# Router logits accumulated by the attentions, layer norm inside the router's block, gathers issued there, normalized rows on ScalarE

## What was changed

Layer norm multiplies by `1/deviation` and the router's weights are linear, so the router's logits can be written as (sum of products with the unnormalized residual) times the new `1/deviation`. The centered router weights `router_c` are appended as 8 columns to the value weights of both attentions, and `out_weight @ router_c` as 8 columns to the output weights. The attentions keep `raw_logits`, the logits of the residual before layer norm; the router multiplies them by `rstd` and adds its bias. The statistics' last part stands in the router's block. ScalarE makes the normalized rows, and the table load is awaited by VectorE only. The first four gathers are issued in the router's block as soon as `src_row` is known; the part that finds the rows stands before the experts' words and the gates. The first router's four groups of weight products follow each other without the router's transposes between them.

```diff
 # prologue, plain attention: columns for the weights (TensorE, VectorE, ScalarE)
+pe.matmul(ps_cols[:, 0:EXPERTS], cst("ones"), router_w[:, :], ...).then_inc(columns_made, 1)
+pe.wait_ge(columns_made, 2); pe.wait_ge(loaded, LOADS * 16)
+pe.matmul(ps_cols[:, EXPERTS:2 * EXPERTS], wo_t[:, 0:P], router_c[:, :], ...)
+pe.matmul(ps_cols[:, 2 * EXPERTS:3 * EXPERTS], wo_t[:, P:P + 1].to_broadcast([P, P]), router_c[:, :], ...)
+dve.scalar_tensor_tensor(out=router_c[:, :], in0=ps_cols[:, 0:EXPERTS], scalar=-1.0 / P, in1=router_w[:, :], ...)
+act.wait_ge(columns_made, 3)
+act.copy(wv_hi[:, P:], router_c[:, :])
+act.copy(wo[:, P:], ps_cols[:, EXPERTS:2 * EXPERTS])
+act.copy(bo_logits[:, :], ps_cols[:, 2 * EXPERTS:3 * EXPERTS])
 # each batch of an attention, VectorE
+def logits_of_x(b):
+    for c in range(CH):
+        dve.scalar_tensor_tensor(out=raw_logits[:, t, :], in0=ps_x[:, (c + 1) * V_COLS - EXPERTS:(c + 1) * V_COLS],
+                                 scalar=scl, in1=bo_logits[:, :], op0=ALU.mult, op1=ALU.add)
 def v(b, p):
     dve.wait_ge(v_done, b + 1)
...
+    logits_of_x(b)
...
     last.then_inc(v_ready, 1)
 # end of a tile
+dve.tensor_tensor(raw_logits[:, n, :], ps_x[:, P:P + EXPERTS], raw_logits[:, n, :], ALU.add)
 dve.tensor_tensor(x_res[:, n, :], ps_x[:, 0:P], x_res[:, n, :], ALU.add).then_inc(res_done, 1)
-pe.matmul(ps_x[:, 0:P], att_t[:, :], wo[:, :], ...)
+pe.matmul(ps_x[:, 0:P + EXPERTS], att_t[:, :], wo[:, :], ...)
 # router, VectorE
-for t in range(TILES):
-    dve.tensor_scalar(xn[:, t, :], x_res[:, t, :], mean_var[:, t, 0:1], rstd[:, t:t + 1], ...).then_inc(xn_ready, 1)
-dve.wait_ge(logits_done, 1)
-then(dve.tensor_tensor(logits[:, :, :], ps_l[:, 0:TILES * EXPERTS]..., rb_wide, ALU.add))
+for t in range(TILES):
+    dve.bn_aggr(mean_var[:, t, :], stats[:, t, :]).then_inc(moments, 1)
+dve.wait_ge(moments, TILES)
+dve.tensor_scalar(rstd[:, :], mean_var[:, :, 1], LN_EPS, None, ALU.add).then_inc(std_in, 1)
+dve.wait_ge(std_out, 1)
+then(dve.reciprocal(rstd[:, :], rstd[:, :]))
+dve.scalar_tensor_tensor(out=minus_mean[:, :], in0=mean_var[:, :, 0], scalar=-1.0, in1=rstd[:, :], ...).then_inc(normalized, 1)
+then(dve.tensor_tensor(logits[:, :, :], raw_logits[:, :, :], wide(rstd[:, :]), ALU.mult))
+then(dve.tensor_tensor(logits[:, :, :], logits[:, :, :], rb_wide, ALU.add))
+dve.wait_ge(tables_in, 16)
...
+dve.wait_ge(found_done, 1)          # this part stood behind the gates
...
+dve.tensor_tensor(src_row[:, :], token[:, :], second[:, :], ALU.subtract).then_inc(src_known, 1)
 # router, ScalarE
+act.wait_ge(std_in, 1)
+act.activation(rstd[:, :], rstd[:, :], ACT.Sqrt).then_inc(std_out, 1)
+act.wait_ge(normalized, 1)
+for t in range(TILES):
+    act.activation(xn[:, t, :], x_res[:, t, :], ACT.Identity, scale=rstd[:, t:t + 1],
+                   bias=minus_mean[:, t:t + 1]).then_inc(xn_ready, 1)
 if beside is not None:
-    beside.keep(act, 0, ps_m[0])
-    beside.keep(act, 1, ps_m[1])
-for q in range(TILES // TPB):       # copies of the transposes, and after them the other two keeps
-    ...
+    for q in range(HEADS // 4):
+        beside.keep(act, q, ps_m[q % 2])
 # router, TensorE: transposes and logits' products gone
 if beside is not None:
+    for q in range(HEADS // 4):
+        beside.products(pe, q, ps_m[q % 2])
 # GpSimd: at the router's end instead of the experts' start
+pool.wait_ge(src_known, 1)
+pool.wait_ge(xn_written, 16 * (TILES // 4))
+for t in range(RING):
+    gather(pool, t)
```

More of the change, by code:

```diff
@@ L101, in behind, with layer_norm_stats @@
     eng.wait_ge(sem, value)
-def layer_norm_stats(nc, sem, x_res, mean_var, stats, rstd, work, sums_ready=True):
+def layer_norm_stats(nc, sem, x_res, mean_var, stats, deviation, rstd, work, sums_ready=True):
     moments, std_in, std_out = sem("moments"), sem("std_in"), sem("std_out")
@@ L123, in _ @@
             dve.wait_ge(std_out, 1)
-            dve.reciprocal(rstd, rstd)
+            dve.reciprocal(rstd, deviation)
             if "vector" in work:
@@ L132, in _ @@
             act.wait_ge(std_in, 1)
-            act.activation(rstd, rstd, ACT.Sqrt).then_inc(std_out, 1)
+            act.activation(deviation, rstd, ACT.Sqrt).then_inc(std_out, 1)
             if "scalar" in work:
@@ L139, in layer_norm_stats, with attention @@
                 {"sync": block.sync, "gpsimd": block.gpsimd, "tensor": block.tensor}[name](work[name])
-def attention(nc, kept, causal, x_res, mean_var, rstd, stats, cst, ident, ident_r, causal_r, weights, split_w=None,
+def attention(nc, kept, causal, x_res, mean_var, rstd, deviation, raw_logits, stats, cst, ident, ident_r, causal_r, weights, split_w=None,
               later=None, ready=None, first=None):
@@ L165, in attention @@
         WCOLS = HEADS * P if causal else 2 * GROUPS * 3 * QUAD
-        V_COLS = P + HEADS if causal else P
+        V_COLS = P + HEADS + EXPERTS if causal else P + EXPERTS
         if causal:
             w_hi, w_lo, wv_hi, wv_lo, wo, bo = ready.w_hi, ready.w_lo, ready.wv_hi, ready.wv_lo, ready.wo, ready.bo
-            layer_norm_stats(nc, sem, x_res, mean_var, stats, rstd[:, :], {})
+            bo_logits = ready.bo_logits
+            layer_norm_stats(nc, sem, x_res, mean_var, stats, deviation[:, :], rstd[:, :], {})
         else:
@@ L172, in attention @@
             wv_hi, wv_lo = sb("wv_hi", [P, V_COLS], F32R), sb("wv_lo", [P, V_COLS], F32R)
-            wv, wo = sb("wv", [P, P], F32), sb("wo", [P, P], F32)
+            wv, wo = sb("wv", [P, P], F32), sb("wo", [P, P + EXPERTS], F32)
+            bo_logits = sb("bo_logits", [P, EXPERTS], F32)
             bv, bo = sb("bv", [P, P], F32), sb("bo", [P, P], F32)
@@ L179, in attention, with router_columns, first_vector @@
             k_st = [sb(f"k_st{p}", [P, HEADS, SEQ], F32R) for p in range(2)]
-            loaded, hi_made = sem("loaded"), sem("hi_made")
-            with nc.sbuf_tensor("a_wqk", [P, WCOLS], F32) as wqk, nc.sbuf_tensor("to_cast", [P, 2, P], F32) as to_cast:
-                first_loads, casts, consts_in = first
+            loaded, hi_made, columns_made = sem("loaded"), sem("hi_made"), sem("columns_made")
+            LOADS = 7
+            with (nc.sbuf_tensor("a_wqk", [P, WCOLS], F32) as wqk, nc.sbuf_tensor("to_cast", [P, 2, P], F32) as to_cast,
+                  nc.sbuf_tensor("a_woT", [P, P + 1], F32) as wo_t, nc.psum_tensor("a_ps_cols", [P, 512], F32) as ps_cols):
+                first_loads, casts, consts_in, small, router_w, router_c = first
+                def router_columns(pe):
+                    pe.wait_ge(consts_in, 16)
+                    pe.wait_ge(small, SMALL_LOADS * 16)
+                    pe.matmul(ps_cols[:, 0:EXPERTS], cst("ones"), router_w[:, :], start=True, stop=True).then_inc(columns_made, 1)
+                    pe.wait_ge(columns_made, 2)
+                    pe.wait_ge(loaded, LOADS * 16)
+                    pe.matmul(ps_cols[:, EXPERTS:2 * EXPERTS], wo_t[:, 0:P], router_c[:, :], start=True, stop=True)
+                    pe.matmul(ps_cols[:, 2 * EXPERTS:3 * EXPERTS], wo_t[:, P:P + 1].to_broadcast([P, P]), router_c[:, :],
+                              start=True, stop=True).then_inc(columns_made, 1)
+                def first_vector(dve):
+                    casts(dve, to_cast)
+                    dve.wait_ge(columns_made, 1)
+                    dve.scalar_tensor_tensor(out=router_c[:, :], in0=ps_cols[:, 0:EXPERTS], scalar=-1.0 / P,
+                                             in1=router_w[:, :], op0=ALU.mult, op1=ALU.add).then_inc(columns_made, 1)
                 def fixed_rows(pool):
@@ L189, in load_all @@
                     first_loads(sp, to_cast)
-                    for dst, name in ((wv, "wv"), (wo, "wo"), (bv, "bv"), (bo, "bo")):
-                        sp.dma_start(dst[:, :], weights[name]).then_inc(loaded, 16)
+                    for dst, name in ((wv[:, :], "wv"), (wo[:, 0:P], "wo"), (bv[:, :], "bv"), (bo[:, :], "bo"),
+                                      (wo_t[:, :], "woT")):
+                        sp.dma_start(dst, weights[name]).then_inc(loaded, 16)
                     sp.dma_start(wqk[:, :], weights["wqk"]).then_inc(loaded, 16)
@@ L212, in lo_parts @@
                     dve.tensor_tensor(wv_lo[:, 0:P], wv[:, :], wv_hi[:, 0:P].bitcast(F32), ALU.subtract)
-                layer_norm_stats(nc, sem, x_res, mean_var, stats, rstd[:, :], {
-                    "sync": load_all, "vector_first": lambda dve: casts(dve, to_cast), "vector": lo_parts,
+                    dve.tensor_tensor(wv_lo[:, P:], router_c[:, :], wv_hi[:, P:].bitcast(F32), ALU.subtract)
+                layer_norm_stats(nc, sem, x_res, mean_var, stats, deviation[:, :], rstd[:, :], {
+                    "tensor": router_columns, "sync": load_all, "vector_first": first_vector, "vector": lo_parts,
                     "scalar_first": hi_parts, "gpsimd": fixed_rows}, sums_ready=False)
@@ L479, in low @@
                                       ALU.subtract).then_inc(xlo_ready, 1)
+                def logits_of_x(b):
```

(95 more changed lines are left out.)

14 lines of the change are left out of this document (4 added, 10 removed).

## The program it belongs to

```python
x = x + attn_a(layernorm(x))    # plain attention, 16 heads of 8, qkv and out projections with biases
x = x + ffn(layernorm(x))       # router (8 experts, top 2), then the experts
x = x + attn_b(layernorm(x))    # causal attention, 16 heads, keys and queries of 128
x = x + ffn(layernorm(x))

def ffn(x):
    logits = x @ router_w.T + router_b
    topv, topi = top_k(logits, 2)
    gates = softmax(topv)
    # sum over the two chosen experts e, weighted by the gates:
    #   (silu(x @ gate_w[e].T) * (x @ up_w[e].T)) @ down_w[e].T
```

## The kernel as it stood

| | before |
|---|---|
| median of 3 runs | 839.55 us (839.2 to 839.75) |
| the profiled execution: its time | 839.7 us |
| its span in the trace | 837.9 us |
| mean granted clock of TensorE | 0.895 |
| busy: TensorE, VectorE, ScalarE, GpSimd | 83%, 61%, 44%, 41% |
| first router, end of statistics to first transpose of gathered rows | 228.66 to 268.7 us; TensorE busy 23.0, VectorE 29.4 us |
| second router, the same | 657.4 to 696.8 us; TensorE busy 14.3, VectorE 24.9 us |
| plain attention, 60 to 180 us | TensorE busy 109.4, VectorE 91.8 us |
| causal attention, 450 to 630 us | TensorE busy 178.2, VectorE 124.2 us |

### Profiler output for the unedited kernel

One profiled execution on the slowest core, in us unless ns is written; L12 is line 12 of the kernel. 1 busy time (PEld: TensorE's weight loads), 2 busy tenths in 40 slices (PEclk: granted clock), 3 DMA queues, 4 the chain that ended last, 5 costly groups with the idle time before them and its releaser, 6 DMA issues. The chain is left out here.

```text
span 837.9 us, 16869 instructions
## 1 busy us (share of the span) xinstructions
PE 693.5 (83%) x5072; PEld 565.4 (67%) x5073; DVE 507.8 (61%) x1383; ACT 369.5 (44%) x841; POOL 340.9 (41%) x492
## 2 busy tenths in 40 slices
PE   1888899998674999997189999999998626999991
PEld 1666666665374888886178887888785525888881
DVE  3767777787276555553676766676671383555554
ACT  5276666666531333332325554555454202333332
POOL 1565545647024566662002222222223025666640
PEclk9689999999875999999579999999999657999996
DMA  8500000000010111121300000000000201111115
GB/s 317 193 1 2 2 0 0 0 0 1 5 56 13 43 45 43 44 43 41 84 1 2 4 2 2 0 1 1 1 1 2 60 0 35 45 44 45 44 32 161
DMA packets 24192, 29.59 MB, mean 35 GB/s; under 512 B 4177, under 2 KB 20178, under 8 KB 23634
## 3 DMA queue, kind: packets, MB, share of 16 engines
q1 hardware_dynamic: 19026, 18.51, 6.8%
q0 software_dynamic: 5120, 10.50, 4.7%
HBM read 20.47 MB, written 8.39 MB: 34 GB/s over the span
## 5 line engine op out<-in xcount | busy, mean ns | idle before, releaser
L379 POOL TENSOR_SCALAR_AFFINE_SELECT cw_probs<-cw_probs 128x256 f32<-128x256 f32 x128 | 52.1, 409 | 154.6 <-ACT cw_probs L421 154.1
L1311 POOL DMA_INDIRECT y_dram<-m_ys,m_dst_row x80 | 78.7, 984 | 69.4 <-DVE m_ys L1261 69.4
L1222 ACT COPY m_hid_t<-m_ps 128x256 f32<-128x256 f32 x80 | 29.8, 372 | 156.3 <-PE m_ps L1181 156.3
L859 POOL DMA_INDIRECT m_xs<-xn_dram,m_src_row x80 | 77.5, 968 | 45.9 <-issue 20.7
L361 POOL TENSOR_TENSOR a_k_st<-a_k_all,consts 96x256 fp32r<-96x256 f32 x128 | 73.7, 610 | 44.9 <-DVE a_k_all L512 44.9
L524 DVE TENSOR_REDUCE a_row_max<-a_ps_s 128x2 f32<-128x512 f32 x128 | 83.6, 684 | 11.8 <-PE a_ps_s L631 11.6
L1189 PEld LDWEIGHTS m_ps<-down_w,m_hid_t 128*128 128x128 f32 x640 | 82.8, 191 | 11.0 <-issue 4.8
L425 ACT ACTIVATE a_probs<-a_ps_st 128x512 f32<-128x512 f32 x128 | 73.9, 598 | 32.2 <-PE a_ps_st L667 31.4
L1189 PE MATMUL m_ps<-down_w,m_hid_t 128*128 x640 | 85.2, 276 | 1.4 <-DVE m_hid_t L1253 1.3
L421 ACT ACTIVATE cw_probs<-c_ps_st 128x512 f32<-128x512 f32 (+1 forms) x128 | 62.6, 492 | 52.4 <-PE c_ps_st L582 49.3
L1253 DVE COPY m_hid_t<-m_ps 128x256 f32<-128x256 f32 x80 | 34.0, 425 | 57.1 <-PE m_ps L1181 57.1
(11 more groups left out here) (235 smaller groups left out, 1841.4 us busy)
## 6 DMA issues: line engine op xcount, KB each, us to landing
m_y<-y_dram SPq DMA_DIRECT2D x16, 256.0 KB, 4.9
gate_lo<-in_gate_w SPq DMA_DIRECT2D x1, 2048.0 KB, 9.2
up_lo<-in_up_w SPq DMA_DIRECT2D x1, 2048.0 KB, 14.3
down_w<-in_down_w SPq DMA_DIRECT2D x1, 2048.0 KB, 18.8
xn_dram<-m_xn SPq DMA_DIRECT2D x8, 256.0 KB, 2.4
m_xs<-xn_dram,m_src_row POOLq DMA_INDIRECT x80, 2.5
y_dram<-m_ys,m_dst_row POOLq DMA_INDIRECT x80, 2.3
cw_probs<-in_c_wqT SPq DMA_DIRECT2D x1, 1024.0 KB
```

Source lines behind the costliest of these rows:

```text
L379: pool.affine_select(out=diag, in_=diag, compare_op=ALU.is_ge, fill=0.0, base=0, pattern=[[0, 2], [1, P]], channel_multiplier=-1).then_inc ...
L859: pool.indirect_dma_start(out=xs[t % RING][:, :], out_offset=None, in_=xn_dram[:, :], in_offset=bass.IndirectOffsetOnAxis(ap=src_row[:, t: ...
L1311: pool.indirect_dma_start(out=y_dram[:, :], out_offset=bass.IndirectOffsetOnAxis(ap=dst_row[:, t - 2:t - 1], axis=0), in_=ys[(t - 2) % RIN ...
```

## Timing with the edit

Faster: a run takes 1.4% less time than it did.

The changed kernel takes 829.47 us (median of 4 runs, 826.53 to 831.38), the kernel before 839.65 us beside it. The ratio is 0.9862, with a 95% interval from 0.9838 to 0.9886: 10.2 us less by the medians. 825 us were forecast, with a range of 818 to 831.

The account below looks back on a forecast made before the run. TensorE was taken to bound the attentions, and a serial VectorE chain the routers, about 40 us each. Terms 11.9 + 7.5 + 0.8 - 0.9 - 0.6 - 4.2 = 14.5 us took 839.5 to 825 us, range 818 to 831.

Parts of the forecast that it names:

- this step in the second router: Second router, reciprocal to top-2: two or three short VectorE operations replace the chain through the rows; top-2 starts about 11.9 us earlier.
- The first router: First router, way to the source rows: the same shortening, limited by TensorE's in-order weight products before the count; 7.5 us gained.
- GpSimd's subtractions: First router: they now disturb a later part of the VectorE chain, costing about 1 us.
- the end of the weight products: First router, TensorE: last two groups, behind ScalarE's rows and two bank copies, end near 239.3 us; the count comes only then.
- ScalarE's sixteen rows: First router, ahead of the last two groups of weight products: about 0.27 us each, from 231.2 us.
- The gathers: Both routers: source rows known about 1.6 us earlier, but four issues must end before the block; 0.4 us gained per router.
- The cost in the attentions: Two new VectorE operations per batch: 3.2 us over 8 plain-attention batches, ahead of v's release, perhaps 1 us in the causal one.
- The 0.6 us at the ends: Last chain of each attention: a cost of 0.3 us on each.
- The start: Kernel start: about 0.9 us cost for columns, more loads and three ScalarE copies before the square root.
- The sum: Whole kernel: 11.9 + 7.5 + 0.8 - 0.9 - 0.6 - 4.2 = 14.5 us gained.
- The strongest way to the other side: Attentions: register-indexed VectorE operations cost over 1 us in 16 batches, first-router products eat the rest: 841 us; slower 0.04.

## Afterwards

### Why the prediction was right in direction and too high in size

**The main cause.** The kernel is 10.2 us faster because the routers' logits no longer pass through the normalized rows. In the second router top 2 starts 3.0 us after the attention's last statistics instead of 14.9. With the logits alone made again from the rows, by transposes and products on TensorE, and the rest of the change kept, the kernel took 844.9 us, 0.45% more than the kernel before, where the change takes 1.38% less. The prediction said 11.9 us for this step in the second router, and 11.9 were measured.

**The first router** was to give 7.5 us on the way to the source rows: a count that starts at 239.3 us instead of 247.7, less about 1 us for GpSimd's subtractions. It gave 5.0. The source rows were known 28.9 us after the statistics instead of 35.5, and 1.6 of these 6.6 us come from the order of the tail (the rows are found ahead of the experts' words and the gates), which the prediction counts with the gathers. The mis-sized term is the end of the weight products, behind which the count stands. ScalarE's sixteen rows were counted at 0.27 us each, the price of a copy of 128x128, and ran at 0.39 (6.26 us for sixteen); the bank copies and the two groups of products behind them were counted at 3.8 us and took 4.6. So the products ended at 248.7 us; in the attention before them 6.7 us had been lost, which puts the forecast of 239.3 at 246.0. The longer operation is one with a scale and a bias for each partition. The Trainium skill (ScalarE: Activation LUTs, What ACT_TABLE_LOAD costs) gives about 93 ns more for each such operand, and the trace is near it: 477 ns for one row with two of them, 207 more than the 270 of the copy. GpSimd's subtractions took back 0.7 us, by one VectorE operation that took 0.90 us instead of 0.17.

A still earlier count would not have been worth its full time. With the count moved ahead of the waiting products it started 6.4 us earlier, and the source rows came only 2.2 us earlier, since GpSimd's weight subtractions now stood between VectorE's comparisons and GpSimd's own next step towards the rows, the names. With the second half of the subtractions behind the names as well, they came 2.9 us earlier again.

**The gathers** were to save 0.4 us in each router and cost about 1.3: finding the rows ahead of the words and gates made the source rows known 1.6 us earlier, but the way from there to the first transpose grew by 2.8 and 3.0. The prediction saw that four issues must end before the block does. It failed in taking the end of an issue for the end of the work. The last issue ended at 685.5 us, the gather landed at 687.0, 2.5 us after its issue began, and the first transpose came at 687.5. That interval from the landing to the transpose is 0.5 us in all ten routers of the profiled executions with four gathers in the block. With one gather in the block and three behind it, the way shrank from 7.1 to 3.9 us, the transpose followed VectorE's last operation by 0.5 us, and the kernel took 824.0 us (0.9791 of the kernel before, against 0.9862). The block did not end before a gather that was issued in it had landed.

**The cost in the attentions** was to be 4.2 us and 0.6 at their ends. In the plain one TensorE's wait for v, the attention's values, grew by 0.26 us a batch, and a step at full clock from 22.98 to 23.46 us: 2 to 4 us over eight batches, around the 3.2 forecast. The profiled execution lost 5.8 there, and the rest of that is not shown to be the change's: four other executions with the same attention code took 212.6, 213.7, 214.5 and 216.4 us for it, where this one took 217.8 and the only one of the kernel before 212.0. Their steps differ by the granted clock, about 23.4 us at full clock and 24.6 at 0.93. The mean of the five is 3.0 us above that one execution of the kernel before. In the causal attention the cost was to be 1 us, and its length did not grow (242.7 and 242.4 us): there TensorE has no wait for v in either trace. The 0.6 us at the ends cannot be told apart from the clock: the last two tiles of the plain attention took 6.33 us in both executions, those of the causal one 5.87 before and 6.37 after, and 5.9 to 6.8 in the other executions.

**The start** cost 0.9 us, as forecast, in the profiled execution, and 0.3 to 0.7 in the five others.

**The sum** was 14.5 us and the measured difference 10.2. The first router fell short by 2.5 us and the gathers by 3.4; the attentions, at about 3.0 us instead of 4.8, gave 1.8 back. That 829.5 still lies within the forecast range owes something to luck: two of the terms were wrong in the same direction, and a third partly made up for them. Since one execution's plain attention can differ by 5 us from another's, 825 cannot be set against 829.5 to the microsecond.

**The strongest way to the other side**, new VectorE operations with indices held in registers that cost over 1 us in each of sixteen batches, did not come: they take 0.15 to 0.23 us like the others.

### What to carry to other kernels

When a long chain is shortened on one engine, go through every engine that runs beside it in program order, one after the other: behind the first wait that is removed stands the next, here ScalarE's rows and then GpSimd's subtractions, and only the last of them says what the change is worth. Gathers that GpSimd issued early at the end of a block had to land before the block could be left; issue there only what lands while other engines still work. A linear product that is added to work already running cost here 0.3 to 0.5 us a batch where TensorE already waited for VectorE and nothing measurable where it did not, against 12 us of serial chain saved in the second router.

### What the runs showed of the hardware

- ScalarE took 0.39 us from row to row with a scale and a bias for each partition, VectorE 0.26 for the same rows (4.19 us for sixteen in the second router of the kernel before). In the first router ScalarE's bank copies, for which TensorE waits, stood behind these rows.
- The end of a block waited for GpSimd's gathers. The next block's first transpose came 0.5 us after the last of four gathers had landed, which was 2.5 to 2.7 us after its issue began. With one gather, which had landed before VectorE was done, it came 0.3 and 0.5 us after VectorE's last operation.
- GpSimd and VectorE hold each other up. Two subtractions of SBUF tiles on GpSimd took 2.5 us beside small operations and 5.8 us beside VectorE's comparisons. VectorE's small operation with two inputs in SBUF took 0.90 us beside one instead of 0.17, and it ended at 251.36 us, when the subtraction had ended at 251.34. The Trainium skill (SBUF — State Buffer, SBUF: two separate sides) calls the port pair that both use "an exclusive lock, not a bandwidth split"; these rows agree.
- The load of the router's tables, whose wait moved from a barrier to VectorE, landed in time in four of the six profiled executions after the change. In two second routers top 2 waited 1.3 us for it; this one is of the kernel with the count moved ahead:

```profile
656.42 0.28 DVE L1014 TENSOR_REDUCE m_top<-m_logits 128x16 f32<-128x128 f32 x1 [1.26 <-DMA m_tables<-in_moe_consts]
```

- TensorE's granted clock in the plain attention is 1.00 (2.4 GHz) in some steps and a mean of 0.93, so in part the lower level of 1.2 GHz, in others, and which ones differs from execution to execution of the same code. The times go with it: the four runs of the changed kernel took 826.5, 828.2, 830.7 and 831.4 us at mean granted clocks of 0.903, 0.899, 0.898 and 0.897. The kernel before ran 838.2 to 843.5 us.
